# Graph attention on one core: score products over all 128 rows, look-ups and key transposes in pieces between products and sums

## The edit

The key buffer gets 128 partitions, of which GpSimd clears all once; `evict` fills 28, and the score products contract over all 128 (the rows of `sel` behind the 28th meet zeros). PE's list is reordered: the look-ups go in four pairs and the key transposes in two halves between score products and sums. DVE's `score` moves from behind the one-hots to behind the first accumulator addition.

```diff
-        keys = sb("keys", [KEYS, 2, OCT * P], BF16)
+        keys = sb("keys", [P, 2, OCT * P], BF16)
...
+            pool.memset(keys[:, :, :], 0.0).then_inc(emptied, 1)
...
-            def turn_keys(o, k, turn):
-                pe.wait_ge(coded[k], 16 * turn + 16)
-                pe.wait_ge(evicted, o + 1)
-                for h in range(2):
-                    pe.wait_ge(gathered[2 * k + h], DONE * turn + DONE)
-                    for m in range(QUAD * h, QUAD * h + QUAD):
-                        last = pe.transpose(ps_key[0:KEYS, m * P:(m + 1) * P],
-                                            row[:, OCT * k + m, D + HEADS:RW].bitcast(BF16), c.ident16[:, :])
-                last.then_inc(turned, 1)
+            def turn_keys(o, k, turn, h):
+                if h == 0:
+                    pe.wait_ge(coded[k], 16 * turn + 16)
+                    pe.wait_ge(evicted, o + 1)
+                pe.wait_ge(gathered[2 * k + h], DONE * turn + DONE)
+                for m in range(QUAD * h, QUAD * h + QUAD):
+                    last = pe.transpose(ps_key[0:KEYS, m * P:(m + 1) * P],
+                                        row[:, OCT * k + m, D + HEADS:RW].bitcast(BF16), c.ident16[:, :])
+                if h == 1:
+                    last.then_inc(turned, 1)
...
-                                     c.sel[0:KEYS, h, :], keys[:, k % 2, j * 2 * P:(j + 1) * 2 * P],
+                                     c.sel[:, h, :], keys[:, k % 2, j * 2 * P:(j + 1) * 2 * P],
...
-            def look(o, k, turn):
-                pe.wait_ge(chained, o + 1)
-                pe.wait_ge(located, o + 3)
-                pe.wait_ge(scored, o + 1)
-                for m in range(OCT):
+            def look_pair(o, k, j):
+                if j == 0:
+                    pe.wait_ge(chained, o + 1)
+                    pe.wait_ge(located, o + 3)
+                    pe.wait_ge(scored, o + 1)
+                for m in (2 * j, 2 * j + 1):
...
-                last.then_inc(looked, 1)
+                if j == ODD - 1:
+                    last.then_inc(looked, 1)
...
-            stepped(pe, [(1, spread_first), (2, look), (1, pair(spread_pair, 1)), (3, scatter_first),
-                         (1, pair(spread_pair, 2)), (3, pair(scatter_pair, 1)), (1, pair(spread_pair, 3)),
-                         (3, pair(scatter_pair, 2)), (0, turn_keys), (3, pair(scatter_pair, 3))], OCTS, ROWS)
+            keys_half = lambda h: lambda o, k, turn: turn_keys(o, k, turn, h)
+            stepped(pe, [(1, spread_first), (2, pair(look_pair, 0)), (1, pair(spread_pair, 1)), (2, pair(look_pair, 1)),
+                         (3, scatter_first), (2, pair(look_pair, 2)), (1, pair(spread_pair, 2)),
+                         (2, pair(look_pair, 3)), (3, pair(scatter_pair, 1)), (1, pair(spread_pair, 3)),
+                         (0, keys_half(0)), (3, pair(scatter_pair, 2)), (0, keys_half(1)),
+                         (3, pair(scatter_pair, 3))], OCTS, ROWS)
...
+            act.wait_ge(emptied, 1)
...
-                nc.scalar.copy(keys[:, k % 2, :], ps_key[0:KEYS, :]).then_inc(evicted, 1)
+                nc.scalar.copy(keys[0:KEYS, k % 2, :], ps_key[0:KEYS, :]).then_inc(evicted, 1)
...
-            stepped(dve, [(1, pair(reduce_pair, 0)), (2, hots), (2, score), (1, pair(reduce_pair, 1)),
-                          (3, rescale), (3, pair(add, 0)), (1, pair(reduce_pair, 2)), (1, locate), (3, pair(add, 1)),
+            stepped(dve, [(1, pair(reduce_pair, 0)), (2, hots), (1, pair(reduce_pair, 1)), (3, rescale),
+                          (3, pair(add, 0)), (2, score), (1, pair(reduce_pair, 2)), (1, locate), (3, pair(add, 1)),
```

More of the change, by code:

```diff
@@ L805, in attend @@
                          "scoring scored exped weighed oh_made scattered added fallen rescaled tables tabled").split())
+    emptied = sem("emptied")
     gathered = [sem(f"gathered{k}") for k in range(2 * ROWS)]
```

## The computation

```python
h = (x @ W).reshape(n, NHEAD, OUT_F)
hl = jnp.sum(a_l * h, axis=-1)
hr = jnp.sum(a_r * h, axis=-1)
e = jax.nn.leaky_relu(hl[row] + hr[col], negative_slope=ALPHA)
e_max = jax.ops.segment_max(e, row, num_segments=n)
ee = jnp.exp(e - e_max[row])
denom = jax.ops.segment_sum(ee, row, num_segments=n)
att = ee / denom[row]
out_h = jax.ops.segment_sum(att[:, :, None] * h[col], row, num_segments=n)
```

## Baseline

| what | value |
|---|---|
| time, median of three runs (lowest to highest) | 6925.19 us (6923.37 to 6947.17) |
| the profiled execution: its time, its span | 6933.55 us, 6931.8 us |
| span by engine, whole program: PE, DVE, ACT, POOL busy | 71%, 56%, 29%, 53% |
| reductions of score products (L988), 440, four in a step | 1223 ns each |
| four score products (L895), in most of the step | 1.03 us |
| one-hot of an octet on DVE (L1020) | 1215 ns |
| granted PE clock from 2009.59 to 2012.59 us | 1.00 |
| granted PE clock in the half microseconds from 2000.09 to 2009.09 us, and from 2013.09 us | 0.50 |

### Profiler output for the unedited kernel

One profiled execution on the slowest core, in us unless ns is written; L12 is line 12 of the kernel. 1 busy time (PEld: TensorE's weight loads), 2 busy tenths in 40 slices (PEclk: granted clock), 3 DMA queues, 4 the chain that ended last, 5 costly groups with the idle time before them and its releaser, 6 DMA issues. The chain is left out here.

```text
span 6931.8 us, 99517 instructions
## 1 busy us (share of the span) xinstructions
PE 4904.5 (71%) x18579; PEld 3125.4 (45%) x18579; DVE 3888.2 (56%) x9359; ACT 2002.7 (29%) x6721; POOL 3640.9 (53%) x3555
## 2 busy tenths in 40 slices
PE   2369995799999999589355556577555565525991
PEld 1135553566666666456234444335344343423661
DVE  7999998677777777623544444432444444540005
ACT  0028884466666666222000000022000000001221
POOL 0478885455555555156377777710777777112004
PEclk9799997766556666589667766878666666657995
DMA  2000001433333336421333333321333333333213
GB/s 100 0 1 1 1 1 56 122 101 101 99 95 98 97 102 99 123 69 48 121 106 102 102 102 102 102 26 37 101 102 103 102 102 102 82 111 111 74 55 117
DMA packets 451024, 567.89 MB, mean 82 GB/s; under 512 B 198909, under 2 KB 346493, under 8 KB 450709
## 3 DMA queue, kind: packets, MB, share of 16 engines
q0 software_dynamic: 154144, 359.82, 19.7%
q1 hardware_dynamic: 245769, 155.79, 7.8%
q10 hardware_dynamic: 51052, 51.61, 2.2%
HBM read 474.21 MB, written 99.17 MB: 83 GB/s over the span
## 5 line engine op out<-in xcount | busy, mean ns | idle before, releaser
L1517 PE MATMUL conv_sum<-conv_sent,conv_oh 128*128 128x256 f32 x3328 | 1265.3, 546 | 1026.4 <-DMA conv_sent<-t_x,conv_few 621.8
L773 POOL DMA_INDIRECT conv_sent<-t_x,conv_few x1664 | 1623.7, 976 | 655.6 <-issue 465.5
L1517 PEld LDWEIGHTS conv_sum<-conv_sent,conv_oh 128*128 128x128 f32 x3328 | 861.4, 271 | 1429.9 <-DVE acc_conv L1536 983.8
L1536 DVE TENSOR_TENSOR acc_conv<-acc_conv,conv_sum 128x256 f32 x1664 | 700.8, 421 | 1186.0 <-PE conv_sum L1517 850.0
L858 POOL DMA_INDIRECT attend_rows<-t_h,attend_few x880 | 848.9, 965 | 685.2 <-ACT attend_wr L957 412.0
L957 ACT ACTIVATE attend_wr<-attend_rows,attend_wr 128x64 f32<-128x64 f32 x3520 | 863.1, 333 | 3.6
L918 PE MATMUL attend_ps_sum<-attend_wr,attend_oh 128*128 128x260 f32 x1760 | 855.7, 637 | 1.0 <-DVE acc_heads L1054 1.0
L271 POOL DMA_INDIRECT slots_dst<-sort_few x544 | 704.5, 1295 | 181.6 <-issue 156.0
L787 ACT COPY conv_few<-idx_d 128x4 int32 (+1 forms) x416 | 80.5, 193 | 2075.4 <-DMA conv_sent<-t_x,conv_few 2075.4
L509 PE MATMUL sort_acc<-sort_hot,sort_l 128*128 128x440 f16 x3128 | 647.8, 348 | 0.0
L918 PEld LDWEIGHTS attend_ps_sum<-attend_wr,attend_oh 128*128 128x128 f32 x1760 | 486.9, 305 | 223.7 <-issue 90.2
(11 more groups left out here) (433 smaller groups left out, 6322.7 us busy)
## 6 DMA issues: line engine op xcount, KB each, us to landing
attend_line<-locals SPq DMA_DIRECT2D x110, 256.0 KB, 3.5
conv_sent<-t_x,conv_few POOLq DMA_INDIRECT x1664, 2.8
experts_w<-in_L_ffn_w_dram SPq DMA_DIRECT2D x16, 1024.0 KB, 10.1
attend_rows<-t_h,attend_few POOLq DMA_INDIRECT x880, 2.8
slots_dst<-sort_few POOLq DMA_INDIRECT x544
slots_in<-zeros SPq DMA_DIRECT2D x1, 8192.0 KB
experts_x<-slots_in SPq DMA_DIRECT2D x8, 1024.0 KB, 5.9
slots_out<-experts_y POOLq DMA_DIRECT2D x8, 896.0 KB, 10.5
```

The lines of the kernel that those rows point to most:

```text
L773: pool.indirect_dma_start(out=ring[:, QUAD * h + k, :], out_offset=None, in_=table[:, :], in_offset=bass.IndirectOffsetOnAxis(ap=few[:, h, ...
L1517: pe.matmul(ps_sum[:, QUAD * (k % 2) + m, 0:D], oh[:, QUAD * k + m, :], sent[:, QUAD * k + m, :], start=True, stop=True).then_inc(scattere ...
L1536: dve.tensor_tensor(here, here, ps_sum[:, QUAD * (k % 2) + m, 0:D], ALU.add).then_inc(added, 1)
```

## Forecast, written ahead of the run

PE at a mean clock of 0.60 bounds attention; at the high clock its step work is 9.8 us and a 12.5 us loop binds. With clock falls, a 12.8 us step saves 1.0 x 110 = 110 us: 6,815 us, range 6,715 to 6,930.

## Timing with the edit

Faster: a run takes 1.1% less time than it did.

The changed kernel took 6859.86 us (median of four runs, 6848.86 to 6867.32) against 6936.06 us for the kernel before, a ratio of 0.9889 with a 95% interval of 0.9861 to 0.9918: faster by 76 us. The forecast was 6,815 us, 45 us too low, and its range holds the time.

A forecast was written before the change was run, and what follows sets the result against it.

The forecast's parts named there:

- the 28 rows: PE in attention: score products over only 28 rows seem to hold the clock at 0.50 while they alternate with sums.
- the look-ups in one piece: PE in attention: the unbroken stretch of look-ups seems to hold the clock down, which falls again at their end.
- the loop by which the moved score costs: Attention step at the high clock: first score product through reductions, later score, five weighings, key copy, next product; about 12.5 us.
- the clock behind that loop: PE waits some 2 us for the key copy, the clock probably falls in part of the steps; step taken as 12.8 us.
- The step before: Attention step of the kernel before: 13.79 us, PE never idle, clock rising once after a sum and the transposes.
- DVE's 10.1 us: DVE's own work in an attention step, about 10.1 us, beside the loop's about 12.5 us.
- The other side: Clock independent of rows: look-ups 2.06 to about 4 us, step 1 to 2 us longer, about 7,080 us; slower 0.17.

## Review

### Why the prediction was right, and where it was too hopeful

**The main cause.** The score products over 128 instead of 28 rows lift PE's granted clock in attention, and with that PE stops setting the step. Put alone into the kernel before, they took 6755.17 us against 6943.91 (ratio 0.9724, 0.9688 to 0.9760), with the clock at 0.92 instead of 0.60. All the rest of the change with 28-row products took 6956.06 us (ratio 1.0008), with the clock at 0.63. The added rows hold zeros, so it is not the values that count. The prediction took the cause from the clock's course in one step of the kernel before: low beside 28-row products though PE never stood, up after a sum and the transposes. Of the two causes that it read from this, the 28 rows were right. The other, the look-ups in one piece, was not: the kernel with the rows alone keeps them in one piece at 0.92, and cutting them in pieces without the rows gave 0.63.

**The other orders gave back more than half of it.** The whole change took 6859.86 us, 105 us more than its rows alone. By runs with 128 rows: PE's old order and early score 6755 us, new order and early score 6796, new order and late score 6860, old order and late score 6905. (Early is VectorE's score ahead of the second reduction, as before; late is behind the first accumulator addition.) So in the new order on PE the moved score costs 64 us, and the new order itself costs 41 us while the score is early. The prediction had the loop by which the moved score costs (first product, reductions, score, five weighings, key copy, next product), and sized it at 12.5 us; a step at the high clock in the trace took 12.2 us, and the 58 short steps 12.4 us on average. That PE would then wait some 2 us for the key copy was right too: the waits were 1.9 us on average.

**The term that was mis-sized** is the clock behind that loop. The prediction said that PE would wait some 2 us for the key copy and that the clock would fall in part of the steps, and put 0.3 us for it: a mean step of 12.8 us. Measured were 13.21 us, so the term came to 0.8 us over the 12.4 of a short step: PE stood up to 2.9 us, most steps behind such a stand started at the low clock (granted 0.50, the 1.2 GHz level), and 43 of 105 steps took 14.0 to 14.3 us. The low-clock step was never worked out. In the trace its price is plain: with sums of 2.1 instead of 1.1 us and slower look-ups ahead of it, the score came 7.35 instead of 5.33 us after the first product, and the step grew by these 2 us. Twelve added products in that wait, with both orders kept, took 6768.06 us (ratio 0.9756, 0.9740 to 0.9772), with the clock at 0.94 and 103 of 105 steps under 13 us. More work on PE made the kernel 92 us faster, which shows that the stand costs by the clock. The change saved 76 us where 110 were forecast; the other 11 of the 45 us by which the time was missed are the kernel before, whose median came out at 6936 us instead of 6925. The step before, which the prediction took as 13.79 us with one rise of the clock in each, was 13.92 us on average: in 9 of 105 steps the clock didn't rise at all, and they took 16.4 us.

**The second thing that was missed** is that a short step would hardly have become shorter with a shorter loop. The prediction gave DVE's 10.1 us as its own work and no bound. With the key copy 0.98 us sooner the kernel took 6789.64 us, but most short steps stayed at 12.0 to 12.4 us; with the score early most stayed at 12.1 to 12.5, and so they did with the rows alone. In the trace of the kernel with the rows alone, DVE's 10 us of work in a step have some 2 us of gaps between them that end by issue or by its own earlier rows, and none by PE. That DVE's chain is the floor is read from these traces; no run shortened it.

**The other side** of the prediction, look-ups that lose their high stretch and a time of 7,080 us, would have needed a clock that doesn't depend on the rows. The whole change with 28-row products stands in for such a kernel, and it took 6956 us: its mean step was 14.22 us against 13.92 before, 0.3 us more and not 1 to 2, so that price was too high as well.

The Trainium skill, "TensorE: Matmul & The Clock Gate", section "What's actually happening", says that the gate follows how busy PE has been recently. This case agrees in part: after 35 of the 44 stands of 2.7 to 2.9 us the clock was low. It doesn't follow the busy time of the profile alone, since PE was busy 199 of 200 us at a clock of 0.60 with 28-row products and 156 of 200 us at 0.92 with 128 rows. Its section "HAM oscillation — how this bites in real kernels" tells of a kernel whose waits throw the clock back in every tile, and advises to arrange the loop so that PE's clock stays up; the run with the twelve added products agrees, 92 us less for 12 products per step.

### What to carry to other kernels

A PE that was busy all the time at a low granted clock was not at its limit here: look which matmuls stand beside the low stretches, and where they contract over few rows, try them over all rows with zeros before any reordering. Once PE has slack, another engine or a loop through several binds, and a wait that it leaves to PE can drop the clock and make the following step the expensive one; so work out a step at either clock and how often each comes, and not one mean step. Undo a change's parts one by one: here one part alone, the rows, was 105 us better than the whole.

### What the runs showed of the hardware that was not expected

- A matmul over 28 rows takes as long as one over 128 (0.60 and 0.61 us for four at the high clock, 1.03 and 1.03 at the low one), yet beside it the clock stayed low: 0.60 and 0.63 in the two kernels with 28-row products, 0.75 to 0.94 in the six with 128 rows. No run tried a number of rows in between.
- Steps under the changing clock fell mostly into a few lengths: 12.1 to 12.7 or 14.0 to 14.3 us after the change (100 of 105), 13.5 to 14.0 us in 96 of 105 steps before and 16.4 us in the other 9. What shortened the loop (the score early, the key copy sooner) made long steps fewer or shorter and left most short ones at 12.0 to 12.5 us. Why the lengths are these no run shows.
